# Norms' rows on SyncE's queue in scans 1 to 3, and an earlier, denser gather of half 0 in the second expert layer

## The chip, the cores and the metric

One core of one Trainium2 chip runs the whole program. The metric is the device time of one execution in microseconds (us), lower is better. It was measured three times before the change; one more execution was profiled.

## The reference, cut to what matters

A macaron block over x of shape (4, 512, 256), all float32:

```python
x = x + 0.5 * ffn(layernorm(x))          # expert layer 1: 64 experts, top 8 of each token
x = x + mamba(layernorm(x))              # 4 sequences, 64 heads, state 128 x 8
x = x + 0.5 * ffn(layernorm(x))          # expert layer 2, the same weights
```

```python
# ffn: probs = softmax(x @ Wr.T); w, idx = top_k(probs, 8); w = w / sum(w)
#      out[t] = sum over the 8 experts of w * ((silu(x @ Wg[e]) * (x @ Wu[e])) @ Wd[e])
# mamba, per sequence and head: B = rmsnorm(x @ WB.T, Bn_w) + bias, C = rmsnorm(x @ WC.T, Cn_w) + bias
#      (rmsnorm over 128 features), both turned by rope(cumsum(theta * dt)); then the scan
#      h = alpha h + beta B_prev x_prev + gamma B x;  y = C h;  out = (y * silu(z)) @ Wout.T
```

## The kernel before, in words

The program is written engine by engine, with its waits on semaphores by hand: each engine works through its own list in order, and a wait holds up everything behind it on that engine. Its stages are: expert layer 1 for all 2048 tokens; scans 0 and 1 (sequences 0 and 1); the routing of tokens' half 0 for expert layer 2; scans 2 and 3, in one loop body that is run twice; expert layer 2, which routes half 1 and then does all blocks.

**A scan** (`prep_*`, then `pairs_*`, `tail_*`) takes the 64 heads as 32 pairs, one pair a turn, four turns to an iteration (`turn_pe`, `turn_act`, `turn_pool`, `turn_dve`, `turn_sp`, with j the turn in the iteration). The engines run pairs in a pipeline: in turn n TensorE projects pair n + 3 (`A_pe`, line 64, three products of split float32) and pair n + 2's angles (`T_pe`), sums the squares for the norm (`ss_pe`, L1217), does pair n - 2's outputs (`Y_pe`, L1411 and L1413), pair n - 1's Gram tiles (`G_pe`, L1347), transposes (`tr_pe`, L1356) and states (`K2_pe`, L1387). ScalarE evicts the projections (`A_act`, L1226 and L1228), the transposes (`K_act`, L1362), and VectorE scales, turns and scans (`F_dve1` L1271, `F_dve3` L1295, `T_dve1` L1168 and L1171, `K_dve2` L1396).

The rms norm's factors are made for two pairs at once, in the odd turns (RG; 15 times a scan, and once more in `prep_act`): ScalarE takes the root of eight rows of sums (`R_act`, L1235), which lie on 8 partitions of 512. For a cheap reciprocal they are spread to 128 partitions of 32 by a transfer within SBUF of 16 KB, issued from ScalarE's own queue: `R_rows_act`, L1242, `rc_in<-decay_t`. It waits for the root and for the last reciprocal, and `K_act` stands right behind it on ScalarE. VectorE takes the reciprocal (`R_dve`, L1247, between `F_dve1` and `F_dve3`), SyncE stores it to DRAM and broadcasts it (`R_sp2`, `R_sp3`).

SyncE's list in a turn (`turn_sp`): rows dt and end for pair n + 2, the angle weights of pair n + 3 (256 KB), the B and C weights of pair n + 4 (1 MB), then row al for pair n + 2, then in odd turns the two steps of the norm. In scan 0 the weights come raw from the input and ScalarE also stores their split form for the later scans.

**Expert layer 2** (`blocks_*`, c = 1) runs 192 blocks of 128 token slots, each for one expert, all engines block by block. Blocks 0 to 31 and 96 up are full or late blocks, 32 to 95 one for each expert. When half 0's results have landed, GpSimd gathers, for each tile t of 128 tokens and each k of 8, the 128 rows of that choice (`gather_pool`, L511, one indirect transfer of 128 KB for each (t, k), 64 for a half), into a ring of four buffers: tile u may start when tile u - 4 is summed (`e_cm`). Half 0's transfer i = 8 t + k also waits until block `paced(i)` has got through VectorE's gate product (`e_hh`, L648). VectorE sums the choices with their weights (`combine_dve`, L522 and L525), transfer i of half 0 behind block `combined(i)`, those for which that is 192 or more after the last block; after that half 1 is gathered and summed, all of it at the end. The first gather waits for as many landed groups of four blocks as half 0's routing needs (`e_land`; SyncE counts group q at its step 4 q + 12).

Of the kernel before, what the change touches and what calls it, by code (L numbers as in the profile page):

```python
# [19 lines left out]
NE, NI, TOPK = 64, 96, 8  # L20
TT = SEQ // P
RT = SG * TT
NH2 = BATCH // SG
NRB = 2 * NE
LB = NRB + NE
HEAD = NE // 2
# [6 lines left out]
NP = NH // 2  # L33
# [35 lines left out]
def build(nc, x_in, w_gu, w_down, w_router, w_att, w_x, w_z, w_dtl, w_dth, a_log, w_out, bias_in, norm_w_in,  # L69
          rank_in, ident_in, cst_in, out):  # L70
    with ExitStack() as ctx:
# [49 lines left out]
        with ExitStack() as ffn_ctx:  # L121
# [106 lines left out]
        e_xgT, e_xe, e_gu, e_sl, e_hh, e_hTm, e_hT, e_dn, e_ys = (  # L228
            ev(n) for n in "e_xgT e_xe e_gu e_sl e_hh e_hTm e_hT e_dn e_ys".split())
# [265 lines left out]
        def gather_pool(e, g, t):  # L495
            h, v = g % NH2, GI[g]
            if t == 0:
                done = g // NH2 * LB
                e.wait_ge(e_land.sem, e.value_load(need[0:1, NE // 4 + h:NE // 4 + h + 1], min_val=e_land.at((done + HEAD + NE) // 4),
                                                   max_val=e_land.at((done + LB) // 4)))  # L500
                e.nop(nofuse=True)
                scattered(e, 0, g // NH2)
                e.wait_ge(e_mt.sem, e_mt.at((g // NH2 + 1) * NH2 * 3 * TOPK))
            u = v * RT + t
            if u >= RING:
                e.wait_ge(e_cm.sem, e_cm.at((u - RING + 1) * TOPK))
            for k in range(TOPK):
                c = (h * RT + t) * TOPK + k
                if h == 0:
                    e.wait_ge(e_hh.sem, e_hh.at(g // NH2 * LB + min(paced(t * TOPK + k), LB - 1)))  # L510
                e.indirect_dma_start(yk[u % RING][k], None, yd[0:NRB * P, :] if h == 0 else yd, bass.IndirectOffsetOnAxis(idx[:, c:c + 1], 0)).then_inc(a_yk[u % RING * 2 + k * 2 // TOPK].sem, 16)  # L511

        def combine_dve(e, g, t, k):
# [27 lines left out]
        START, LATE = 110, 10  # L541
        part = lambda n: n - HEAD if HEAD <= n < HEAD + NE else None
        listed = lambda n: n if n < HEAD else n - NE
        paced = lambda i: START + 4 * i // 3
        combined = lambda i: max(NRB + i, paced(i)) + LATE

        def blocks_pe(e, c):
            B = c * LB
# [92 lines left out]
        def blocks_dve(e, c):  # L641
            B = c * LB

            def hidden(n):
                e.wait_ge(e_sl.sem, e_sl.at(B + n + 1))
                if B + n >= 2:
                    e.wait_ge(e_hTm.sem, e_hTm.at(B + n - 1))
                e.tensor_tensor(hh[n % 2][:, :], sg[n % 2][:, :], gub[n % 2][:, NI:NI2], ALU.mult).then_inc(e_hh.sem, 1)  # L648

            def hidden_rows(n):  # L650
                e.wait_ge(e_hTm.sem, e_hTm.at(B + n + 1))
                if B + n >= 2:
                    e.wait_ge(e_dn.sem, e_dn.at(B + n - 1))
                e.tensor_copy(hT[n % 2][:, :], hTb[n % 2][0:NI, 0:P]).then_inc(e_hT.sem, 1)

            for n in range(LB + BACK):
                if n < LB:
                    hidden(n)
                if 0 <= n - BACK < LB:
                    hidden_rows(n - BACK)  # L660
                if 4 <= n < 4 + 3 * TOPK:
                    match_dve(e, NH2 * c + 1, 1, n - 4)
                for i in range(RT * TOPK):
                    if n == combined(i) and n < LB:
                        combine_dve(e, NH2 * c, i // TOPK, i % TOPK)
            for t in range(RT):
                for k in range(TOPK):
                    if combined(t * TOPK + k) >= LB:
                        combine_dve(e, NH2 * c, t, k)
                token_dve(e, NH2 * c, t)  # L670

# [254 lines left out]
        def prep_act(e, b):  # L926

            for i in range(2 if is_first(b) else 0):
                wb_high_act(e, i, i, None)
                th_high_act(e, i, i, None)  # L930
            e.wait_ge(e_p1.sem, e_p1.at(b + 1))
            parts = ((sp_e[0:NH, 0, :], W[0][0:NH, :]), (tok(sp_e, 1), steps_of(0)), (tok(sp_e, 2), steps_of(1)))
            for s in range(2):
                ins = e.activation(lamk[:, s], tail_of(s), ACT.Sigmoid)
            ins.then_inc(e_p3.sem, 1)
            for o, i in parts:
                ins = e.activation(o, i, ACT.Abs)
            ins.then_inc(e_pc.sem, 1)
            A_act(e, b * NP, 0, [0])
            e.wait_ge(e_pc.sem, e_pc.at(6 * b + 1))  # L940
            e.activation(hm(sp_e), hm(sp_e), ACT.Exp, scale=-1.0)
            e.activation(tm(sp_e), tm(sp_e), ACT.Exp, scale=-1.0).then_inc(e_pc.sem, 1)
            e.activation(neg_a[:, :], neg_a[:, :], ACT.Exp).then_inc(e_pc.sem, 1)
            A_act(e, b * NP, 0, [1])
            e.wait_ge(e_pc.sem, e_pc.at(6 * b + 3))
            e.activation(neg_a[:, :], neg_a[:, :], ACT.Copy, scale=-1.0).then_inc(e_pc.sem, 1)
            e.wait_ge(e_pu.sem, e_pu.at(b + 1))
            e.activation(hm(sp_l), hm(sp_u), ACT.Ln)
            e.activation(tm(sp_l), tm(sp_u), ACT.Ln).then_inc(e_pc.sem, 1)
            A_act(e, b * NP, 0, [2, 3])  # L950
            e.wait_ge(e_pc.sem, e_pc.at(6 * b + 5))
            e.wait_ge(e_p6.sem, e_p6.at(b + 1))
            e.activation(alpha, dth, ACT.Exp, scale=neg_a[:, 0:1]).then_inc(e_pc.sem, 1)
            A_act(e, b * NP + 1, 1, [0, 1])
            A_act(e, b * NP + 1, 1, [2, 3])
            R_act(e, b * (NP // 2))
            R_rows_act(e, b * (NP // 2))
            e.wait_ge(e_p5.sem, e_p5.at(b + 1))
            src = W[2][CL:P, :].rearrange("p (k a q) -> p k q a", k=NC, a=2)
            e.activation(decay_t[CL:P, :, :, :], src, ACT.Copy).then_inc(e_p3.sem, 1)  # L960
            if is_first(b):
                wb_high_act(e, 2, 0, 1)
# [77 lines left out]
        def wb_load_sp(e, b, q, j):  # L1040
            if is_first(b):
                e.wait_ge(e_wbs.sem, e_wbs.at(q))
                e.nop(nofuse=True)
                e.dma_start(wb_raw[:, :], pair_of(w_att, q)[:, 0:BCW]).then_inc(a_wbr.sem, 16)
            else:
                e.dma_start(wb[j % 2][:, :, :].bitcast(F32), pair_of(watt_dram, q)[:, :, 0:BCW]).then_inc(a_wb[j % 2].sem, 16)
# [73 lines left out]
        def prep_sp(e, b):  # L1120
            e.wait_ge(e_p4.sem, e_p4.at(b + 1))
            e.nop(nofuse=True)
            for a in range(2):
                r = slice(a * NP, (a + 1) * NP)
                e.dma_start(row_dram[:, a, 0:SEQ], hrow[r, 0:SEQ]).then_inc(a_roww.sem, 16)
                e.dma_start(row_dram[:, a, 2 * SEQ:ROWW], hrow[r, 2 * SEQ:ROWW]).then_inc(a_roww.sem, 16)
                for kp in range(2):
                    dst = row_dram[:, kp, SEQ + a * (SEQ // 2):SEQ + (a + 1) * (SEQ // 2)]
                    s4 = hrow[r, SEQ:2 * SEQ].rearrange("p (t k c) -> p t k c", t=TT, k=2)
                    e.dma_start(dst.rearrange("q (t c) -> q t c", t=TT), s4[:, :, kp, :]).then_inc(a_roww.sem, 16)  # L1130
            e.wait_ge(a_roww.sem, a_roww.at(8 * (b + 1)))
            e.nop(nofuse=True)
            dt_sp(e, 0, 0)
            al_sp(e, 0, 0)
            R_sp2(e, b * (NP // 2), 0)
            dt_sp(e, 1, 1)
            R_sp3(e, b * (NP // 2), 0)
            end_sp(e, 0, 0)
            al_sp(e, 1, 1)
            end_sp(e, 1, 1)  # L1140
# [93 lines left out]
            e.wait_ge(a_r1.sem, a_r1.at(gm))  # L1234
            e.activation(stdr, SSB[0:36, :], ACT.Sqrt, scale=1.0 / NS, bias=eps_nm[0:36, 0:1]).then_inc(e_sr.sem, 1)  # L1235

        def R_rows_act(e, gm):
            e.wait_ge(e_sr.sem, e_sr.at(gm + 1))
            e.nop(nofuse=True)
            e.wait_ge(e_rc.sem, e_rc.at(gm))  # L1240
            e.nop(nofuse=True)
            e.dma_start(rc_in[:, :], stdr[NORM_ROWS, :].rearrange("r (c w) -> r c w", w=32)).then_inc(a_r1.sem, 16)  # L1242
# [236 lines left out]
        def turn_act(e, b, it, first, last):  # L1479

            N, Q, NB = b * NP + it * UN, it * UN, NP // UN
            for j in range(UN):
# [8 lines left out]
                    T_act2(e, n + 1, j + 1)  # L1491
                if RG:
                    R_act(e, gm + 1)
                    R_rows_act(e, gm + 1)
                if K:
                    K_act(e, p, jp, 0, 0)
                if last and j >= 2:
# [67 lines left out]
        def turn_sp(e, b, it, first, last):  # L1565

            N, Q, NB = b * NP + it * UN, it * UN, NP // UN
            for j in range(UN):
# [16 lines left out]
                if not last:  # L1585
                    e.wait_ge(e_pj.sem, e_pj.at(4 * (n + 3)))
                    e.nop(nofuse=True)
                    if not is_first(b):
                        wb_load_sp(e, b, q + 4, j)
                if not (last and j >= 2):  # L1590
                    e.wait_ge(e_D.sem, e_D.at(n + 1))
                    e.nop(nofuse=True)
                    al_sp(e, q + 2, j + 2)
# [329 lines left out]
```

## Time and profile before

| | us |
|---|---|
| median of 3 runs | 3418.41 (3412.65 to 3425.39) |
| the profiled execution | 3423.88 |
| its span (what the profile covers) | 3422.1 |

| stage, us from the span's start | TensorE busy | VectorE busy | granted clock |
|---|---|---|---|
| scan 0, 605 to 1165 | 494.92 of 560 | 488.64 | 0.96 |
| scan 1, 1184 to 1740 | 516.09 of 556 | 463.26 | 0.97 |
| scan 2, 1803 to 2357 | 518.42 of 554 | 450.86 | 0.98 |
| scan 3, 2404 to 2916 | 482.42 of 512 | 432.82 | 0.97 |
| expert layer 2 up to its last block, 2960 to 3326 | 290.52 of 366 | 135.83 | 0.88 |
| its tail, 3326 to 3418 | 8.80 of 92 | 41.04 | 0.53 |

How to read rows: PE is TensorE, PEld its weight loads, DVE VectorE, ACT ScalarE, POOL GpSimd, SP SyncE; ACTq, SPq and POOLq are the issuing queues. Times start at the span's start. In a timeline row stand start, duration, engine, line, what is written from what, the count, and in brackets how long the engine was idle before it and what it then waited for. The granted clock 1.00 is 2.4 GHz, 0.50 is 1.2 GHz.

### The profile page before, as it was taken

How to read it: one execution, taken by the hardware profiler on the slowest of the kernel's cores; microseconds unless marked ns; L12 is line 12 of the kernel's file. 1: busy time of each engine (PE TensorE's matmuls, PEld its weight loads, DVE VectorE, ACT ScalarE, POOL GpSimd, SP SyncE). 2: the span in 40 equal slices, each digit the busy share in tenths (PEclk: the TensorE clock that was granted, in tenths of full speed). 3: DMA queues.
4: the chain of work that ended last, by engine and by line, in shares of the span. 5: the costliest groups of instructions: out<-in, count | busy, mean ns of one | idle time of the engine just before them, and what ended most of it. 6: DMA issues, size and time to landing. Idle time of an engine off the chain costs nothing.

```text
span 3422.1 us, 83947 instructions
## 1 busy us (share of the span) xinstructions
PE 2807.0 (82%) x28752; PEld 2121.9 (62%) x28752; DVE 2326.7 (68%) x3926; ACT 1817.7 (53%) x3740; POOL 1501.9 (44%) x1354
## 2 busy tenths in 40 slices
PE   4229997789999789999867999998899998449980
PEld 3118885466666557776655767776677776348870
DVE  5205344799999478888855899894798987333354
ACT  1006654576776166667515777763677774126550
POOL 2460045344444344454401666661465664330256
PEclk7559998899999799999979999999999998669995
DMA  9737896556665256555304666651666662547883
GB/s 389 235 126 229 255 291 201 168 183 197 203 201 181 75 166 172 165 158 161 104 1 144 170 175 180 176 143 58 170 175 172 180 166 77 215 145 252 270 286 112
DMA packets 315371, 609.75 MB, mean 178 GB/s; under 512 B 59152, under 2 KB 163728, under 8 KB 314128
## 3 DMA queue, kind: packets, MB, share of 16 engines
q1 hardware_dynamic: 265824, 500.50, 48.8%
q0 software_dynamic: 24576, 67.14, 6.2%
q10 hardware_dynamic: 24752, 39.33, 3.1%
q8 instruction: 120, 1.97, 0.2%
q14 instruction: 99, 0.81, 0.1%
HBM read 446.25 MB, written 159.51 MB: 177 GB/s over the span
## 4 chain that ended last, share of the span: by engine, by line
PE 55%; DVE 11%; ACT 9%; issue 8%; DMA 6%; another core or an unknown queue 6%; ACTq 2%; POOL 2%; SPq 1%; DVEq 0%; POOLq 0%
PE bank L64 22%; PE bank L572 6%; PE bank L1217 4%; PE bank L1347 3%; PE bank L1387 3%; PE bank L1413 2%; PE bank L1411 2%; PE bank L563 2%; DMA xh<-xd 2%; ACT btr L1362 2%; PE cs_sn L586 2%; DVE cum L1171 2%; ACT L1235 2%; PE bank L586 2%
## 5 line engine op out<-in xcount | busy, mean ns | idle before, releaser
L64 PE MATMUL bank<-xh,wb 128*128 128x512 f32 x2048 | 678.2, 412 | 89.1 <-ACT btr L1362 55.9
L64 PEld LDWEIGHTS bank<-xh,wb 128*128 128x128 f32 x2048 | 367.9, 190 | 206.2 <-ACT btr L1362 75.1
L1226 ACT ACTIVATE xbc<-bank,norm_w 128x512 f32<-128x512 f32 x512 | 350.9, 685 | 234.4 <-PE bank L64 228.0
L1303 POOL TENSOR_TENSOR rot<-rot,tmp 128x512 f32<-128x512 f32 x256 | 330.4, 1290 | 234.3 <-DVE tmp L1295 234.3
L64 PE MATMUL bank<-xl,wb 128*128 128x512 f32 x1024 | 406.7, 397 | 0.0
L572 PE MATMUL bank<-wgu,xgT 128*128 (+1 forms) x1536 | 328.8, 338 | 93.3 <-issue 85.4
L648 DVE TENSOR_TENSOR hh<-sg,bank 128x96 f32<-128x96 f32 x384 | 97.7, 254 | 423.9 <-ACT sg L622 248.3
L1315 POOL TENSOR_TENSOR sq<-cst,rho 128x512 f32<-128x512 f32 x128 | 133.6, 1043 | 495.8 <-DVE xbc L1271 273.8
L1295 DVE SCALAR_TENSOR_TENSOR rot<-xbc,bias,cs_sn 128x1024 f32<-128x1024 f32 x256 | 325.7, 1272 | 8.6 <-DVE xbc L1271 6.7
L1304 POOL TENSOR_TENSOR rot<-rot,tmp 128x512 f32<-128x512 f32 x256 | 330.5, 1291 | 0.0
L1295 DVE SCALAR_TENSOR_TENSOR tmp<-xbc,bias,cs_sn 128x1024 f32<-128x1024 f32 x256 | 326.4, 1275 | 0.0
L1320 POOL TENSOR_TENSOR xc<-xc,sq 128x512 f32<-128x512 f32 x128 | 163.5, 1277 | 352.3 <-DVE xwp L1282 352.3
L1271 DVE TENSOR_TENSOR xbc<-xbc,rr_bc 128x1024 f32<-128x1024 f32 x256 | 308.7, 1246 | 4.7 <-DMA rr_bc<-rr_dram 2.8
L572 PEld LDWEIGHTS bank<-wgu,xgT 128*128 128x128 f32 x1536 | 250.3, 197 | 98.7 <-issue 97.4
L1228 ACT ACTIVATE sq<-bank 128x512 f32<-128x512 f32 x512 | 303.6, 593 | 4.6 <-PE bank L1217 3.6
L1217 PE MATMUL bank<-sq,cst 128*32 128x512 f32 x1024 | 245.2, 599 | 31.7 <-ACT sq L1228 31.0
L1362 ACT ACTIVATE btr<-bank 128x512 f32<-128x512 f32 x256 | 140.5, 595 | 243.8 <-PE bank L1356 242.9
L1413 PE MATMUL bank<-st,rot 128*64 128x16 f32 x3584 | 243.0, 214 | 0.0
L1413 PEld LDWEIGHTS bank<-st,rot 128*64 128x64 f32 x3584 | 230.4, 144 | 0.0
L64 PEld LDWEIGHTS bank<-xl,wb 128*128 128x128 f32 x1024 | 193.8, 189 | 47.8
L1411 PEld LDWEIGHTS bank<-x1p,sq 128*64 128x64 f32 x2048 | 134.3, 142 | 130.8 <-issue 117.1
L616 ACT ACTIVATE xgT<-bank 128x256 f32<-128x256 f32 x384 | 146.1, 380 | 129.9 <-issue 65.6
(293 smaller groups left out, 5849.6 us busy)
## 6 DMA issues: line engine op xcount, KB each, us to landing
wb<-watt_dram SPq DMA_DIRECT2D x96, 1024.0 KB
rr_bc<-rr_dram SPq DMA_DIRECT2D x128, 512.0 KB, 6.5
yd<-ys SPq DMA_DIRECT2D x96, 512.0 KB
wd<-w_down SPq DMA_DIRECT2D x384, 96.0 KB
dt_bc<-row_dram SPq DMA_DIRECT2D x256, 128.0 KB
al_bc<-row_dram SPq DMA_DIRECT2D x256, 128.0 KB
watt_dram<-wb ACTq DMA_DIRECT2D x29, 1024.0 KB, 5.3
xd<-xg SPq DMA_DIRECT2D x12, 2048.0 KB, 23.2
```

The costliest lines, as they stand in the source:

```text
L64: ins = e.matmul(dst, a, m, start=start and c == 0, stop=stop and c == n - 1, skip_group_check=not (start and stop))
L572: ins = e.matmul(gub[n % 2][:, 0:NI2], xgT[n % 3][:, k, :], w, start=k == 0, stop=k == KD - 1)
L1217: ins = e.matmul(SSB[32 * ty:32 * ty + 32, :], one_hot[:, first:first + 32], sq4[:, 2 * ty + eo, :], start=j % 2 == 0 and eo == 0, stop=j ...
L1226: e.activation(xbc[j % 4][:, i, :], of(i)[:, :], ACT.Copy, scale=norm_w[:, i:i + 1])
L1228: e.activation(sq4[:, i, :], of(i)[:, :], ACT.Square).then_inc(e_X.sem, 1)
L1271: e.tensor_tensor(both, both, r.unsqueeze(1).to_broadcast([P, 2, SEQ]), ALU.mult).then_inc(dst.sem, 1)
L1295: ins = e.scalar_tensor_tensor(o[:, 2 * ty:2 * ty + 2, :], X[:, i, :].unsqueeze(1).to_broadcast([P, 2, SEQ]), bias_of(i), cs_sn[:, :, :], ...
L1303: e.tensor_tensor(R[:, 2 * ty, :], R[:, 2 * ty, :], tmp[:, 2 * ty + 1, :], ALU.subtract)
L1304: ins = e.tensor_tensor(R[:, 2 * ty + 1, :], R[:, 2 * ty + 1, :], tmp[:, 2 * ty, :], ALU.add)
L1362: e.activation(btr[:, eo, :], XBANK[x][:, :], ACT.Copy).then_inc(e_bt.sem, 1)
L1411: e.matmul(o, m1[:, (a * TT + t) * CL:(a * TT + t + 1) * CL], c4(x1p[j][:, :])[:, a * TT + t], start=True, stop=True)
L1413: ins = e.matmul(y[CL:P, k, w:w + PW].rearrange("p (a d) -> p a d", a=2), R[:, 2 + eo, CL * k:CL * k + CL], hist[:, eo, :, :, k], start=eo ...
```

## The change

Two edits. In scans 1 to 3 the 16 KB transfer of the norm's rows leaves ScalarE's list and is issued from SyncE's, behind the weights and ahead of row al (in the preparation: behind the eight stores of the rows and ahead of the wait for them); scan 0 stays as it was. In expert layer 2, half 0's gather gets another pace: transfer i from block 104 + i on instead of 110 + 4 i / 3; in expert layer 1 the pace stays.

```diff
-        paced = lambda i: START + 4 * i // 3
-        combined = lambda i: max(NRB + i, paced(i)) + LATE
+        paced = lambda c, i: START + 4 * i // 3 if c == 0 else HEAD + NE + 8 + i
+        combined = lambda c, i: max(NRB + i, paced(c, i)) + LATE
...
@@ prep_act
             R_act(e, b * (NP // 2))
-            R_rows_act(e, b * (NP // 2))
+            if is_first(b):
+                R_rows(e, b * (NP // 2))
...
@@ prep_sp, behind the stores of the rows
+            if not is_first(b):
+                R_rows(e, b * (NP // 2))
             e.wait_ge(a_roww.sem, a_roww.at(8 * (b + 1)))
...
-        def R_rows_act(e, gm):
+        def R_rows(e, gm):
             e.wait_ge(e_sr.sem, e_sr.at(gm + 1))
             e.nop(nofuse=True)
             e.wait_ge(e_rc.sem, e_rc.at(gm))
...
@@ turn_act
                     R_act(e, gm + 1)
-                    R_rows_act(e, gm + 1)
+                    if is_first(b):
+                        R_rows(e, gm + 1)
...
@@ turn_sp, behind the load of the B and C weights
+                if RG and not is_first(b):
+                    R_rows(e, gm + 1)
                 if not (last and j >= 2):
                     e.wait_ge(e_D.sem, e_D.at(n + 1))
```

Here NRB is 128, HEAD 32, NE 64, START 110, LATE 10; `combined` comes out as 138 + i in both versions wherever it is below 192.

## Rows read from the trace of the kernel before

**Rows 1.** The page: the chain that ended last, shares by engine.

```profile
PE 55%; DVE 11%; ACT 9%; issue 8%; DMA 6%; another core or an unknown queue 6%; ACTq 2%; POOL 2%; SPq 1%; DVEq 0%; POOLq 0%
```

**Rows 2.** Busy time by stretch, steady turns of scan 1: length, engines, PEclk, DMA share, GB/s.

```profile
1316.40:1642.90 326.50, 313.22 (x4095) 230.55 (x4094) 293.21 (x375) 224.17 (x396) 161.46 (x133) 1.00 0.59 164
```

**Rows 3.** The same view, L1235 alone (table load and root), steady turns of scans 1 to 3.

```profile
1316.40:1642.90 326.50, 21.64 (x22) 1.00 0.59 164
1908.70:2263.60 354.90, 23.60 (x24) 1.00 0.62 173
2467.60:2822.80 355.20, 23.60 (x24) 1.00 0.62 173
```

**Rows 4.** Timeline of TensorE: the first projection behind the transposes, even and odd turn.

```profile
1569.88 0.51 PE L64 MATMUL bank<-xh,wb 128*128 128x512 f32 x1 [0.25 <-ACT btr L1362]
1584.79 0.50 PE L64 MATMUL bank<-xh,wb 128*128 128x512 f32 x1 [0.72 <-ACT btr L1362]
```

**Rows 5.** Timeline of ScalarE in that odd turn.

```profile
1582.54 0.68 ACT L1235 ACTIVATE decay_t<-bank,eps_nm 36x512 f32<-36x512 f32 x1
1583.36 0.62 ACTq L1242 DMA_DIRECT2D rc_in<-decay_t  x1
1584.14 1.09 ACT L1362 ACTIVATE btr<-bank 128x512 f32<-128x512 f32 x2 [0.92 <-PE bank L1356]
```

**Rows 6.** Timelines of ScalarE and VectorE: the rows' issue and their reciprocal, three odd turns.

```profile
1345.86 0.62 ACTq L1242 DMA_DIRECT2D rc_in<-decay_t  x1
1351.97 0.35 DVE L1247 RECIPROCAL rc<-rc_in 128x32 f32<-128x32 f32 x1 [2.02 <-DMA rc_in<-decay_t]
1375.96 0.64 ACTq L1242 DMA_DIRECT2D rc_in<-decay_t  x1
1589.23 0.35 DVE L1247 RECIPROCAL rc<-rc_in 128x32 f32<-128x32 f32 x1 [1.78 <-DMA rc_in<-decay_t]
2555.98 0.62 ACTq L1242 DMA_DIRECT2D rc_in<-decay_t  x1
2559.99 0.35 DVE L1247 RECIPROCAL rc<-rc_in 128x32 f32<-128x32 f32 x1
2585.34 0.62 ACTq L1242 DMA_DIRECT2D rc_in<-decay_t  x1
```

**Rows 7.** The view of tile rc_in: idle time of its engine before it, us, times.

```profile
  DMA rc_in<-decay_t: 53.1, 36
```

**Rows 8.** Timeline of SyncE's issues ahead of and in that odd turn.

```profile
1580.83 0.57 SPq L1046 DMA_DIRECT2D wb<-watt_dram  x1
1581.83 1.19 SPq L1146 DMA_DIRECT2D al_bc<-row_dram  x2
```

**Rows 9.** Busy time by stretch in that odd turn; the last column is GB/s.

```profile
1579.00:1586.00 7.00, 6.28 (x127) 4.74 (x124) 6.19 (x11) 4.55 (x7) 2.53 (x3) 1.00 0.67 215
1584.00:1585.00 1.00, 0.28 (x2) 0.21 (x2) 0.84 (x3) 0.86 (x2) 0.00 (x0) 1.00 1.07 406
1586.00:1589.20 3.20, 3.20 (x42) 2.49 (x42) 1.45 (x2) 2.71 (x6) 1.04 (x1) 1.00 0.17 48
```

**Rows 10.** Timeline of TensorE: the preparation of scan 2.

```profile
1847.81 0.50 PE L64 MATMUL bank<-xh,th 128*128 128x512 f32 x1 [1.65 <-ACT decay_t L960]
```

**Rows 11.** Timeline of GpSimd: half 0's last transfer, half 1's first and seventeenth.

```profile
3325.37 0.94 POOL L511 DMA_INDIRECT sq<-yd,idx  x1 [0.31 <-issue]
3326.61 0.95 POOL L511 DMA_INDIRECT keep<-yd,idx  x1 [0.30 <-issue]
3347.07 0.94 POOL L511 DMA_INDIRECT xc<-yd,idx  x1 [0.30 <-issue]
```

**Rows 12.** Timeline of VectorE: half 0's tile 6 finished, half 1's tile 5 begun.

```profile
3331.82 1.00 DVE L525 SCALAR_TENSOR_TENSOR ex<-sq,w,ex 128x256 f32<-128x256 f32 x2
3383.89 0.35 DVE L522 TENSOR_SCALAR lg<-xt,w 128x256 f32<-128x256 f32 x1 [1.35 <-issue]
```

**Rows 13.** Busy time by stretch, L648 alone: blocks before and beside the gather.

```profile
3086.50:3190.40 103.90, 18.34 (x73) 1.00 0.79 251
3198.40:3323.40 125.00, 20.83 (x82) 0.99 0.92 294
```

More of the change, by code:

```diff
@@ L509, in gather_pool @@
                 if h == 0:
-                    e.wait_ge(e_hh.sem, e_hh.at(g // NH2 * LB + min(paced(t * TOPK + k), LB - 1)))
+                    e.wait_ge(e_hh.sem, e_hh.at(g // NH2 * LB + min(paced(g // NH2, t * TOPK + k), LB - 1)))
                 e.indirect_dma_start(yk[u % RING][k], None, yd[0:NRB * P, :] if h == 0 else yd, bass.IndirectOffsetOnAxis(idx[:, c:c + 1], 0)).then_inc(a_yk[u % RING * 2 + k * 2 // TOPK].sem, 16)
@@ L663, in blocks_dve @@
                 for i in range(RT * TOPK):
-                    if n == combined(i) and n < LB:
+                    if n == combined(c, i) and n < LB:
                         combine_dve(e, NH2 * c, i // TOPK, i % TOPK)
@@ L667, in blocks_dve @@
                 for k in range(TOPK):
-                    if combined(t * TOPK + k) >= LB:
+                    if combined(c, t * TOPK + k) >= LB:
                         combine_dve(e, NH2 * c, t, k)
```

## The prediction, made before the changed kernel was run

> **What bounds the kernel now.** I read the page first, for the chain that ended last: TensorE carries 55% of it, VectorE 11%, ScalarE 9%, GpSimd 2% [rows 1]. Both edits lie at the joints of that chain, so I then took the two places by stretch and by timeline.
>
> In the steady turns of a scan TensorE is busy 313.2 of 326.5 us at a granted clock of 1.00, that is the 2.4 GHz level [rows 2]. The root's line stands twice in two turns (its table load and itself), so its count gives the period of two turns: 326.5/11 = 29.68 us, 354.9/12 = 29.58, 355.2/12 = 29.60; over all 35 it is 29.62 [rows 3]. Two things limit it. One is TensorE itself: where VectorE's reciprocal waited for nothing, one issue of the rows follows the other after 2585.34 - 2555.98 = 29.36 us. In that time TensorE idles about a microsecond, behind the evicted transposes: 0.25 us in even turns, 0.72 in odd ones [rows 4]. The other is a circle through the norm's rows: issue, landing, reciprocal, rotation, states, projections, angles, root, next issue. At 1345.86 the reciprocal came 6.11 us after the issue and the next issue 30.10 us after it, so the rest of the circle is 23.99 us [rows 6]. The period is then the larger of 29.36 and 23.99 + landing; 29.62 speaks for a mean landing of 5.6 us. The reader is to see that a landing over 5.4 us costs its full excess and one below it nothing; VectorE's whole wait there, 53.1 us in 36 places [rows 7], is mostly slack of VectorE.
>
> Why 16 KB take 6 us: SyncE has just issued a megabyte of weights, and then row al, 2 x 128 KB [rows 8]. From 1579 to 1589.2 the engines moved 7 x 215 + 3.2 x 48 = 1659 KB, which is all that was issued there (1655 KB: end, th, wb, al and the rows). After 1586 only 154 KB came, and still the reciprocal began at 1589.23 [rows 6, 9]: the rows arrive with the last of the backlog, although they have a queue to themselves.
>
> In expert layer 2 a block takes 103.9/73 = 1.42 us without the gather and 125.0/82 = 1.52 beside its 62 transfers [rows 13]: 0.134 us of delay per transfer. After the last block GpSimd issues all of half 1, 64 transfers of some 1.25 us (1.24 from the first row to the second, 20.46/16 = 1.28 to the third) and little else [rows 11], and the kernel ends with their sums.
>
> **The change part by part.**
> *ScalarE, odd turns.* The transfer's issue and its two waits stand between root and evicted transposes, 1583.22 to 1584.14, 0.62 us of it the issue [rows 5]. Without it the eviction starts when its first half is transposed, as in even turns, and TensorE's idle time falls from 0.72 to 0.25: its floor becomes 29.36 - 0.47 = 28.89 us. A second limit on this would be the root itself; it ends at 1583.22, 0.9 us before the eviction does begin, so 0.47 fits.
>
> *SyncE, odd turns.* It is free of the weights' issue at 1581.40 and would wait for the root until 1583.22, issue some 0.6 us, and let al go at about 1584.0 instead of 1581.83 [rows 5, 8]. Nobody waits: al serves the turn after next, and SyncE's next issue is behind the reciprocal, 5 us later. I cost it at nothing; were al needed at once it would be 2 us of VectorE in each odd turn.
>
> *The landing.* The rows now stand in SyncE's queue behind the weights, as they come today, but ahead of al. Al's 262 KB at the 406 GB/s of the loaded stretch are 0.65 us [rows 9]; at the 215 of the whole stretch 1.2 us, and if the order in a queue is no matter nothing. I take 0.65, the row nearest to the moment. Landing 5.6 - 0.65 = 4.95, circle 28.94, and since landings scatter (6.11, 5.87, 4.01 in rows 6) the larger of the two limits lies a little over both: 29.03. That saves 0.59 us in 35 turn pairs, 20.7 us; the ten other pairs of the 45, at the ends of the scans, take the floor's 0.47 each, 4.7 us.
>
> *Preparation, scans 1 to 3.* There ScalarE's next item behind the transfer holds TensorE, which waits 1.65 us [rows 10]; 0.6 us of it goes, three times: 1.8 us. SyncE issues the rows behind its stores, and the wait for these comes later than the rows' issue; I cost that at nothing, 0.6 us three times if wrong.
>
> *The gather.* The new pace says block 104, but the gate of landed results is later: by the reference's own routing of the second layer half 0 fills 34 whole blocks, so 25 groups must have landed, and SyncE counts the 25th at its step 108. From there one transfer a block, 32 of them to about block 140. Then the ring rules: tile 4 needs tile 0 summed, which `combined` puts behind block 145, and tiles 5, 6 and 7 follow at 153, 161 and 169. A tile takes 8 x 1.25 = 10 us, seven blocks, so half 0 is gathered at about block 176 instead of 2 us after the last one. Half 1 needs 40 landed groups (94 blocks, step 168) and, for its tiles 0 and 1, the sums of half 0's tiles 4 and 5, behind blocks 177 and 185: 16 transfers go beside the last blocks. Its tile 2 needs tile 6, whose last two choices are summed after the blocks, until 3331.82 + 1.00 = 3332.8 [rows 12]. So half 1's seventeenth transfer goes at about 3333.0 instead of 3347.07 [rows 11], 14.1 us earlier, and the rest follows at 1.25 us each; the sums wait for it, and `combined` leaves VectorE's order as it is. The price: 18 more transfers run beside blocks, 18 x 0.134 = 2.4 us (0 to 7 for bounds, the latter if a denser gather costs three times as much). Gain 11.7 us.
>
> **Sum.** 20.7 + 4.7 + 1.8 + 11.7 = 38.9 us. The profiled execution took 3423.88 (span 3422.1), 5.5 above the median of the runs, so I take the sum off the median: 3418.4 - 38.9 = 3379.5, forecast 3380. Its own range: if order in the queue gives 1.2 us instead of 0.65 all 45 pairs reach 28.89, 45 us in all; if it gives 0.3, 28 us; with the runs' own spread 3366 to 3394.
>
> **Rivals.**
> *B, the landing stays at 5.6 us.* For it: an extra queue didn't help the rows either. Against it: al no longer goes ahead. Then only pairs below the crossing gain, 4.7 us and some 3 in the others, and 1.8 + 11.7 elsewhere: 21 us, 3397. The Trainium skill, DMA: Bandwidth & Descriptors, section "Issuing engines are not separate DMA queues", says that transfers from any issuing engine share the same 16 engines and that the issuer changes only sequencer time; by that rule B is the result.
>
> *C, the rows land later, the other side.* On their own queue they may overtake part of the megabyte, on SyncE's they can't. Price: all of it at 406 GB/s would be 2.6 us, half of it 1.3; in 35 pairs 45 us slower, less the 18 us of the other terms: 3445. It decides from half a microsecond of extra landing (18/35). Against it: with a queue of their own they come with the last bytes already [rows 9]. The Trainium skill, same page, section "Queues, rings and completion order", has each DMA engine turn between the queues that have work, packet by packet; by that rule C is the result. The trace does not agree in this turn: 6 us for 16 KB is no alternation with the weights.
>
> *D, the tail does not move.* VectorE's last three tiles, from 3383.89 on, take over 11 us each, more than GpSimd's 10 [rows 12]; if VectorE runs at that pace for all eight tiles, they end where they end now. For it: the idle time ahead of that row names no transfer but issue. Against it: tiles 2 to 4 do wait for transfers at GpSimd's pace. Then only the scans' 27 us: 3391.
>
> **Chances.** Forecast 0.66, B 0.14, D 0.12, C 0.08. A difference of 0.5%, 17 us, is about what can be told from none here. The forecast and D are past it, B lies near it and falls to "same" in half of its cases: faster 0.80, same 0.12, slower 0.08. The range reaches from 3362 (the best sum and the runs' spread) to 3402, over B, and leaves out C.
>
> **What would show it.** In odd turns the idle time ahead of the projections is 0.25 us as in even ones; the root's count gives 28.9 to 29.1 us for two turns; VectorE's wait for the rows falls well below 53 us though TensorE's period shrinks; the rows' reciprocal comes about 5 us after an SPq issue. In expert layer 2 half 1's first transfer goes near block 177 and its seventeenth some 9 us after the last block. I am wrong if the period stays at 29.6 (B), if the reciprocal comes 6.5 us or more after the issue (C), or if the time from the last block to the end stays at some 94 us (D).

## The result and the profile after: the scans gain as forecast, the expert blocks lose more

The changed kernel takes 3431.78 us (median of 42 runs) against 3425.26 us (42 runs of the kernel before beside them): a ratio of 1.0022, interval 1.0013 to 1.0030. It is a little slower. The forecast, 3380 us and faster, was wrong. Of all executions behind the numbers below one, of the later version `rows_only`, ran at a granted clock of 0.625 and took 4310.81 us; the ratios leave it out.

Two parts of the forecast came as worked out. The root's line alone, over the same 35 pairs of turns as [rows 3] (columns: length, busy time with count, PEclk, DMA share, GB/s):

```profile
1316.10:1635.30 319.20, 21.64 (x22) 1.00 0.61 168
1898.00:2247.00 349.00, 23.60 (x24) 1.00 0.63 176
2447.80:2795.70 347.90, 23.60 (x24) 1.00 0.63 176
```

These are 1016.1 us instead of 1036.6, a period of 1016.1/35 = 29.03 us. The timeline of an odd turn shows SyncE's issues [rows 8], TensorE's projection [rows 4] and VectorE's reciprocal [rows 6]:

```profile
1577.46 0.69 SPq L1245 DMA_DIRECT2D rc_in<-decay_t  x1
1578.40 1.20 SPq L1149 DMA_DIRECT2D al_bc<-row_dram  x2
...
1578.43 0.73 PE L64 MATMUL bank<-xh,wb 128*128 128x512 f32 x2 [0.25 <-ACT btr L1365]
...
1582.03 0.35 DVE L1250 RECIPROCAL rc<-rc_in 128x32 f32<-128x32 f32 x1 [0.47 <-DMA rc_in<-decay_t]
```

and the view of tile `rc_in` the wait over the whole kernel [rows 7] (us, times):

```profile
  DMA rc_in<-decay_t: 26.6, 27
```

The idle time behind the evicted transposes is 0.25 us in the odd turn too; the rows stand ahead of al and are used 1582.03 - 1577.46 = 4.57 us after their issue instead of 5.87; the wait for them has halved.

The loss is in expert layer 2. By stretch, VectorE's `hh` alone (one per block), first the kernel before, from block 96 to 191 and from there to the end:

```profile
3179.10:3323.40 144.30, 24.14 (x95) 0.99 0.90 289
3323.40:3422.10 98.70, 0.00 (x0) 0.54 0.40 123
```

and after:

```profile
3153.10:3355.60 202.50, 24.15 (x96) 0.86 0.69 219
3355.60:3435.60 80.00, 0.00 (x0) 0.54 0.37 118
```

| stretch | before | after | difference |
|---|---|---|---|
| up to block 96 | 3179.1 | 3153.1 | -26.0 |
| blocks 96 to 191 | 144.3 | 202.5 | +58.2 |
| last block to the end | 98.7 | 80.0 | -18.7 |
| span | 3422.1 | 3435.6 | +13.5 |

These are two single executions; the medians of 42 lie 6.5 us apart, and single ones of either kernel scatter over 24 and 31 us.

Beside the gather the DMA share and the bytes per second fall (0.90 to 0.69, 289 to 219): it isn't the memory that is full. GpSimd's timeline shows what is new, the first transfer, a transfer inside the ring's first release, and the first of half 1:

```profile
3173.39 0.97 POOL L511 DMA_INDIRECT keep<-yd,idx  x1 [162.11 <-DVE hh L648]
...
3242.22 0.95 POOL L511 DMA_INDIRECT keep<-yd,idx  x1 [15.61 <-DVE xn L525]
3243.47 0.95 POOL L511 DMA_INDIRECT keep<-yd,idx  x1 [0.30 <-issue]
...
3321.59 0.94 POOL L511 DMA_INDIRECT keep<-yd,idx  x1 [11.32 <-DVE lg L525]
```

By the time the landed blocks let the gather start, at block 109, its waits for the blocks from 104 on are satisfied, and by the time the ring frees a tile its eight blocks are past: the transfers go out in runs, ten at 3173 and then six times eight, 1.25 us apart with hardly a gap ("<-issue": GpSimd waits for nobody). In each run of eight only two or three blocks pass in 10 us instead of seven.

What happens in a run, in steps of 2 us through the first (TensorE, weight loads, VectorE, ScalarE, GpSimd, PEclk, DMA share, GB/s):

```profile
3174.00:3176.00 2.00, 2.00 (x15) 1.78 (x14) 0.80 (x3) 0.91 (x4) 1.39 (x3) 1.00 0.87 206
3176.00:3178.00 2.00, 2.00 (x15) 1.82 (x14) 0.29 (x1) 0.70 (x2) 1.70 (x2) 1.00 0.94 304
3178.00:3180.00 2.00, 0.95 (x5) 0.31 (x3) 0.00 (x0) 0.18 (x2) 1.39 (x3) 1.00 0.68 211
3180.00:3182.00 2.00, 0.65 (x4) 0.66 (x5) 0.54 (x2) 0.52 (x2) 1.59 (x2) 1.00 0.50 143
3182.00:3184.00 2.00, 1.26 (x5) 0.50 (x3) 0.00 (x0) 0.00 (x0) 1.49 (x2) 0.55 0.42 125
```

The run begins at 3173.39; for some 5 us, four transfers, TensorE still issues 15 matmuls in 2 us, then five or four. The granted clock is still 1.00 from 3178 to 3182, while TensorE is busy 1.6 of 4 us, and falls to the 1.2 GHz level only behind that: the low clock (0.86 on average in these blocks) comes after the standstill and does not begin it. What the engines wait for, in the timeline of the same run:

```profile
3181.35 0.91 PE L572 MATMUL bank<-wgu,xgT 128*128 x4 [2.25 <-issue]
...
3184.18 0.38 ACT L616 ACTIVATE xgT<-bank 128x256 f32<-128x256 f32 x1 [2.49 <-remote]
...
3184.71 0.94 POOL L511 DMA_INDIRECT xt<-yd,idx  x1 [0.30 <-issue]
...
3187.75 0.25 ACT L622 ACTIVATE sg<-bank 128x96 f32<-128x96 f32 x1 [3.18 <-remote]
```

The gate's matmuls (L572) end at 3182.26 and the Silu (L622) that takes them starts at 3187.75, with ScalarE idle for 3.18 us ahead of it, 2.1 us after GpSimd's last transfer of the run had ended. In the program this Silu waits for TensorE's matmuls and for VectorE's product of two blocks before, which was done at 3175.71, and for no transfer. So the hand-over, from the end of one engine's work to the start of the next engine's, is what comes late. The profile names no releaser it knows ("remote"), and TensorE's wait is put down to "issue".

### The profile page after: what moved, and what is told of

Same layout as the page of the kernel before. It is cut to its first block, busy times and chain, and to the rows that moved or that the text cites. A ratio compares the mean times of both kernels' runs of the same rounds, so it can differ in the third digit from the quotient of the medians.

```text
span 3435.6 us, 83925 instructions
## 1 busy us (share of the span) xinstructions
PE 2830.6 (82%) x28752; PEld 2137.0 (62%) x28752; DVE 2326.5 (68%) x3926; ACT 1817.1 (53%) x3740; POOL 1495.5 (44%) x1354
## 4 chain that ended last, share of the span: by engine, by line
PE 61%; DVE 9%; ACT 7%; another core or an unknown queue 7%; issue 6%; DMA 5%; POOL 2%; ACTq 1%; SPq 1%; DVEq 0%; POOLq 0%
PE bank L64 22%; PE bank L572 6%; PE bank L1220 5%; PE bank L1350 4%; PE bank L1414 3%; PE bank L1416 3%; PE bank L1390 3%; PE bank L563 2%; PE cs_sn L586 2%; ACT btr L1365 2%; PE bank L1359 2%; PE bank L586 2%; DMA xh<-xd 2%; DMA xg<-xd 1%
## 5 line engine op out<-in xcount | busy, mean ns | idle before, releaser
L572 PE MATMUL bank<-wgu,xgT 128*128 (+1 forms) x1536 | 339.4, 346 | 118.8 <-issue 91.6
L648 DVE TENSOR_TENSOR hh<-sg,bank 128x96 f32<-128x96 f32 x384 | 97.7, 254 | 472.4 <-ACT sg L622 269.0
L572 PEld LDWEIGHTS bank<-wgu,xgT 128*128 128x128 f32 x1536 | 258.5, 202 | 127.7 <-issue 126.8
```

Of the source, the lines that this page charges most:

```text
L572: ins = e.matmul(gub[n % 2][:, 0:NI2], xgT[n % 3][:, k, :], w, start=k == 0, stop=k == KD - 1)
```

## Experiments

Ratios are to the kernel before, run beside each kernel on the same chip, with their 95% intervals. Theory "runs": unbroken runs of the gather's transfers hold the hand-overs back. Rival "count": each transfer beside a block has a price, and there are 80 of them now instead of 62.

**The two edits apart.** `rows_only` takes the old pace in both layers, `gather_only` leaves the rows on ScalarE.

```diff
 rows_only:    paced = lambda c, i: START + 4 * i // 3
 gather_only:  paced as changed, R_rows_act as in the kernel before
```

> The norms' rows on SyncE in scans 1 to 3, the gather at the pace of before in both expert layers. Theory 'runs' (unbroken runs of gather transfers stall the blocks of expert layer 2; the scans gained as forecast): 26 us less than the kernel before (a ratio of 0.992), expert layer 2's blocks 96 to 191 back at 144 to 146 us, the time from the last block to the end at 98 us. If moving the rows had itself slowed expert layer 2, the blocks would still take about 200 us and the kernel would lie within 10 us of the kernel after.

> The rows as in the kernel before, the new pace of the gather in expert layer 2. Theory 'runs': blocks 96 to 191 take some 200 us instead of 144, the end comes 18 us sooner after the last block, in all 38 to 42 us slower than the kernel before (ratio 1.011 to 1.012). If the two edits harm each other only together, it would be 12 us faster, as I had forecast for this edit.

`rows_only`: 3395.75 us against 3420.72, ratio 0.9928 (0.9904 to 0.9952). `gather_only`: 3456.73 us, 1.0110 (1.0083 to 1.0136), 36 us slower where 38 to 42 were expected. Blocks 96 to 191 of the two:

```profile
3146.50:3290.90 144.40, 24.16 (x95) 1.00 0.90 288
```

```profile
3175.70:3375.30 199.60, 24.13 (x95) 0.89 0.70 222
```

Each edit does by itself what it does in the pair. The rows gain 25 us, the gather loses more than that.

**Which part of the rows' move pays.** `rows_behind_al` issues them behind al instead of ahead of it.

```diff
 (on rows_only)
-                if RG and not is_first(b):
-                    R_rows(e, gm + 1)
                 if not (last and j >= 2):
...
                     al_sp(e, q + 2, j + 2)
+                if RG and not is_first(b):
+                    R_rows(e, gm + 1)
```

> The kernel rows_only with one change: in the odd turns of scans 1 to 3 SyncE issues al's 2 x 128 KB first and the norms' rows behind them. Forecast's term (al's 256 KB in front are 0.65 us of landing): the landing goes back to some 5.6 us, the period of two turns from 29.05 to 29.5 us, 35 x 0.45 = 16 us slower than rows_only, some 10 us faster than the kernel before. Rival 'issue only' (all of the gain is ScalarE's freed time, the order in SyncE's queue is no matter): within 4 us of rows_only.

3408.21 us against 3411.75, ratio 0.9996 (0.9981 to 1.0011), where some 10 us less than the kernel before were expected: nothing that can be told from none is left of the gain. The root's line over the 35 pairs, and the wait for the rows:

```profile
1310.30:1636.00 325.70, 21.62 (x22) 0.99 0.59 164
1900.10:2255.20 355.10, 23.58 (x24) 0.99 0.62 173
2456.90:2809.90 353.00, 23.58 (x24) 1.00 0.62 174
```

```profile
  DMA rc_in<-decay_t: 50.8, 37
```

1033.8 us against 1015.3 in `rows_only` (320.6 + 347.5 + 347.2): 18.5 us, 16 were expected. The rival "issue only" falls. What ScalarE's freed time is worth alone, 1036.6 - 1033.8 = 2.8 us, can't be told from none: `gather_only`, `runs_of_8` and `runs_of_4` below, whose scans are those of the kernel before, take 1032.5, 1032.5 and 1039.1 us for the same pairs. The landing binds, and 256 KB in front of 16 KB decide it: the rows are issued at most 0.1 us later behind al than ahead of it (0.22 to 0.26 us after the root's end in the mean of a scan, 0.16 ahead), but used 5.17 us after their issue instead of 4.47 (means over the 35 pairs; 5.35 in the kernel before). ScalarE's freed time does show behind al too, in pairs of 28.89 to 28.98 us where the landing is short (29.32 and more in the kernel before); the late landings take it back. So both limits of the prediction had to come down. Al held back with the rows left on ScalarE was not run; by the floor of 29.36 us it would be worth at most (29.62 - 29.36) x 35 = 9 us, an estimate.

**Same number of transfers, other grouping.** Both start from the kernel before; in expert layer 2 the 8, or 4, transfers of a group wait for one block.

```diff
-  ... min(paced(t * TOPK + k), LB - 1) ...
+  ... min(paced(together(g // NH2, t * TOPK + k)), LB - 1) ...
+  together = lambda c, i: i if c == 0 else i // 8 * 8 + 4     # runs_of_4: i // 4 * 4 + 2
```

> The kernel before with one change: in expert layer 2 the eight transfers of a tile wait for one and the same block, so that they are issued as one run of eight; 64 transfers over the same 82 blocks as before, same mean rate, same order of the sums. Theory 'runs': each run of eight costs some 5.7 us (10 us in which three blocks pass instead of seven), 7 runs beside blocks, less the 7.5 us that 56 transfers cost before: 30 to 35 us slower (ratio 1.009 to 1.010). Rival 'count' (each transfer beside a block has its price, however it is grouped; the change lost because 80 instead of 64 went beside blocks): within 4 us of the kernel before.

> As runs_of_8, but four transfers wait for one block, in runs of four with a pause of a block or so between: the same 64 transfers over the same 82 blocks. Theory 'runs' with a price that rises with the length of the run (0.13 us per transfer in runs of one to three, 0.29 in runs of three to five at one per block, 0.92 in runs of eight): 64 x 0.15 to 0.3 us above the 0.13, at most 12 us slower than the kernel before. If any run that isn't broken by a wait cost the same per transfer, 0.92, it would be the 46 us of runs_of_8. Rival 'count' is at 0, within 4 us.

`runs_of_8`: 3466.36 us against 3420.72, ratio 1.0138 (1.0106 to 1.0171), 46 us slower, more than the 30 to 35 expected. `runs_of_4`: 3420.46 us against 3411.75, 1.0018 (1.0004 to 1.0033), 6 us slower by the ratio. Blocks 96 to 191, first in runs of eight, then of four:

```profile
3168.10:3355.70 187.60, 24.15 (x96) 0.89 0.69 219
```

```profile
3176.30:3325.50 149.20, 24.14 (x96) 1.00 0.87 279
```

The same transfers over the same blocks cost 43 us more in eights and 5 more in fours: "count" falls. The price is that of a run's later half, as the 2 us steps showed. With 95 blocks at the 1.42 us of a block without gather [rows 13], 134.9 us, the price of one transfer beside blocks is (187.6 - 134.9)/58 = 0.91 us in eights, (149.2 - 134.9)/61 = 0.23 in fours and (202.5 - 134.9)/80 = 0.85 in the changed kernel; the kernel before had (144.3 - 134.9)/62 = 0.15.

**The changed kernel without its runs, in two ways.** `one_per_block` lets nothing go in a group; `spaced` leaves the changed pace and puts a pause behind each transfer.

```diff
 one_per_block:
+  paced = lambda c, i: START + 4 * i // 3 if c == 0 else START + i + 4 * (i >= 32)
+  if h == 0 or g // NH2 == 1 and t < 2:      # half 1's first two tiles wait for blocks 178 to 191
+      ... min(paced(g // NH2, (h * RT + t) * TOPK + k), LB - 1) ...
 spaced, behind each transfer of half 0 in layer 2:
+  e.memset(pause[:, :], 0.0).then_inc(e_pause.sem, 1)      # 128 x 640
+  e.wait_ge(e_pause.sem, e_pause.at(t * TOPK + k + 1))
```

> The kernel after with another pace in expert layer 2: half 0's transfers from block 110 one per block (tiles 0 to 3 at 110 to 141, tiles 4 to 7 at 146 to 177), and half 1's first two tiles also one per block, 178 to 191; nothing is let go in a group. 78 transfers beside blocks, nearly as many as in the kernel after. Theory 'runs': a wait on a block between two transfers breaks the run, so each costs the 0.13 us of the kernel before: blocks 96 to 191 in 148 us, the end some 17 us sooner after the last block, 26 + 15 = 41 us faster than the kernel before, 3384. Rival 'count': 78 x 0.7 us, blocks in some 195 us, within 10 us of the kernel before. A result between, some 0.4 us per transfer, would say that a gap of 0.2 us does not break a run.

> The kernel after, with a GpSimd memset of 2.5 KB a partition behind each transfer of half 0 in expert layer 2, waited for before the next, some 0.7 us of pause each. Groups of eight are still let go together by the ring, but are no longer issued back to back. Theory 'runs, by their being unbroken': about 2 us a transfer as in the kernel before, the 64 take all the blocks from 108 on, blocks 96 to 191 in 145 to 155 us, no transfers of half 1 beside blocks, the time of rows_only within 8 us (3390 to 3404). If it is the letting go in groups, however spaced, or the count: blocks 96 to 191 in over 180 us, slower than the kernel before.

`one_per_block`: 3385.03 us against 3420.72, ratio 0.9896 (0.9863 to 0.9928). `spaced`: 3384.21 us against 3411.75, 0.9911 (0.9888 to 0.9934); its number of microseconds lies below the expected ones since the kernel before took less in that comparison, the 27.5 us of gain are the 25.0 of `rows_only` and 2.5 more. Against what I expected, half 1's first 16 transfers were not all left for the end: they went from block 187 on in one run, six of them ahead of the last block's product. Blocks 96 to 191, `one_per_block` and then `spaced`, and GpSimd's timeline in the latter:

```profile
3148.60:3306.20 157.60, 24.05 (x95) 0.99 0.88 279
```

```profile
3150.30:3300.10 149.80, 24.11 (x95) 0.99 0.90 286
```

```profile
3199.28 0.95 POOL L514 DMA_INDIRECT xc<-yd,idx  x1 [0.27 <-POOL pause L516]
3200.23 0.65 POOL L516 MEMSET pause<- 128x640 f32 x1
```

79 transfers beside blocks cost 157.6 - 134.9 = 22.7 us, 0.29 each, where 80 in runs cost 67.6. That is more than the 0.13 I expected: at one per block the transfers still follow each other without a gap in groups of up to four, where in the kernel before they did in groups of up to three, and mostly singly. In `spaced` the ring still frees eight at a time; with 0.65 us of memset and 0.27 of wait between two transfers the blocks run nearly as before. A pause is enough, and it needs no wait for a block.

**Is it what the transfers move?** `after_plain` replaces layer 2's indexed transfers by plain ones of the same shape on the same queue.

```diff
-  e.indirect_dma_start(yk[u % RING][k], None, yd..., IndirectOffsetOnAxis(idx[:, c:c + 1], 0))...
+  e.dma_start(yk[u % RING][k], yd[(t * TOPK + k) * P:(t * TOPK + k + 1) * P, :])...
```

> The kernel after, with the gather of expert layer 2 left without its indices: each of its 128 transfers is a plain one of GpSimd's queue, of 128 consecutive rows of 1 KB into the same buffer, let go by the same waits. What it gathers is not what the tokens need. It tells what in a run it is that stalls the blocks. If it is the landing bytes or packets (the same 128 KB in 128 rows each): blocks 96 to 191 in over 180 us, as in the kernel after. If it is GpSimd's work on indexed transfers: 138 to 150 us, and the total falls by more than 50 us since the tail's issues are also shorter.

3358.93 us against 3411.75. Blocks 96 to 191:

```profile
3143.70:3297.10 153.40, 24.18 (x96) 0.98 0.89 288
```

Eight transfers go out in 4.3 us (first row below), denser than the indexed ones, and the blocks take 153.4 us instead of 202.5 (138 to 150 expected). So neither the bytes nor the packets that land make the standstill. The first run of this version is longer than 5 us: ten transfers and, after 0.23 us, one more. The hand-overs stay in time at its end (the gate's matmuls end at 3170.65, the Silu starts at 3170.69), and where TensorE stands later it waits for a landing that the profile names:

```profile
3163.78 4.34 POOL L514 DMA_DIRECT2D keep<-yd  x8 [160.92 <-DVE hh L651]
3168.08 1.11 POOL L514 DMA_DIRECT2D xt<-yd  x2
3169.41 0.54 POOL L514 DMA_DIRECT2D xt<-yd  x1 [0.23 <-DVE hh L651]
...
3169.81 0.84 PE L575 MATMUL bank<-wgu,xgT 128*128 x4
...
3170.69 0.25 ACT L625 ACTIVATE sg<-bank 128x96 f32<-128x96 f32 x1 [0.30 <-PE bank L575]
...
3179.74 0.44 PE L566 MATMUL bank<-ident,xh 128*128 128x128 f32 x2 [3.29 <-DMA xh<-xd]
```

So eleven plain transfers in 6.2 us do not do what five indexed ones do. Whether a plain run of 10 us would, no run here shows. The Trainium skill, DMA: Bandwidth & Descriptors, section "SWDGE vs HWDGE vs iDMA", says that GpSimd's transfers, direct and indexed, have their descriptors written by software into rings in the on-chip memory; here the two kinds differ by 49 us, so what they share there does not explain the standstill by itself.

**Versions that beat both.** `early_sums` lets VectorE sum half 0 ten blocks behind its transfers; `rows_all_scans` is `one_per_block` with the rows on SyncE in scan 0 too; `pause_by_four` is `early_sums` with a pause behind every fourth transfer.

```diff
 early_sums (on one_per_block):
+  paced = lambda c, i: START + 4 * i // 3 if c == 0 else START + i
+  combined = lambda c, i: max(NRB + i if c == 0 else 0, paced(c, i)) + LATE
+  if h == 0 or g // NH2 == 1 and t < 3:
 rows_all_scans (on one_per_block; the preparation likewise, and ScalarE's issue goes):
-  if RG and not is_first(b):
+  if RG:
...
 pause_by_four (on early_sums):
+  if g // NH2 == 1 and (h == 0 or t < RING) and k % 4 == 3:   # memset and wait as in spaced
```

> one_per_block with VectorE's sums of half 0 in expert layer 2 ten blocks behind their transfer (from block 120) instead of from block 138 on, so that the ring holds nothing back: half 0's 64 transfers at blocks 110 to 173, half 1's first 18 at 174 to 191, all one per block. 4 more transfers beside blocks at the price of one_per_block, 0.29 us each, and 4 fewer of 1.25 us behind them: 4 us less than one_per_block, 40 us faster than the kernel before (ratio 0.988). If the fewer gaps let the runs grow (there is no pause at blocks 142 to 145 any more), the price rises towards the 0.9 us of runs of eight and it would be slower than one_per_block by 10 us or more.

> one_per_block with the norms' rows on SyncE's queue in scan 0 too. If scan 0 is bound as the other scans are: a quarter of 26 us more is gained, some 8 us less than one_per_block. If SyncE in scan 0 stands behind waits for the weights' splitting (its queue holds loads and stores of them there), the rows go late and scan 0 is slower by 1 us or more per pair of turns, 15 us or more in all.

> early_sums with a GpSimd memset of 0.65 us, waited for, behind every fourth transfer of half 0 and of half 1's first four tiles in expert layer 2. In early_sums GpSimd issued 18 transfers in a row around the last block, VectorE then stood 9.53 us for a hand-over that came when the run ended, and GpSimd 11.91 us for VectorE's sums. Theory 'runs': with no more than four in a row the blocks 96 to 191 take about 150 us instead of 157.4, GpSimd's wait ahead of half 1's fifth tile falls from 11.9 us to 5 or less, less some 4 us of pauses behind the blocks: 10 us less than early_sums, a ratio to the kernel before of 0.987 or 0.988. If the wait stays at 11 us and the blocks at 157, it is not the unbroken run that holds the hand-overs back, and the pauses only cost: some 4 us more than early_sums.

> one_per_block once more, beside pause_by_four on the same chip, so that the two can be compared: a ratio to the kernel before of 0.988 to 0.992, 5 to 8 us above pause_by_four by theory 'runs'.

`early_sums`: 3385.65 us against 3417.34, ratio 0.9906 (0.9886 to 0.9925), no gain over `one_per_block`: its blocks took 157.4 us as expected, but its tail lost what they won. GpSimd issued 18 transfers in a row around the last block; VectorE then stood for a hand-over until the run ended, and GpSimd for VectorE's sums:

```profile
3326.87 0.94 POOL L511 DMA_INDIRECT sq<-yd,idx  x1 [0.30 <-issue]
...
3329.12 0.42 DVE L539 TENSOR_TENSOR xs<-xs,bank 128x256 f32<-128x256 f32 x1 [9.53 <-remote]
...
3339.72 0.94 POOL L511 DMA_INDIRECT keep<-yd,idx  x1 [11.91 <-DVE xn L525]
```

With the pauses both waits go; VectorE's first token, GpSimd's transfer at the same place, and blocks 96 to 191:

```profile
3301.43 0.42 DVE L545 TENSOR_TENSOR xs<-xs,bank 128x256 f32<-128x256 f32 x1 [1.38 <-issue]
...
3320.45 0.95 POOL L514 DMA_INDIRECT keep<-yd,idx  x1 [0.27 <-issue]
```

```profile
3143.90:3298.40 154.50, 24.04 (x95) 1.00 0.89 285
```

`pause_by_four`: 3371.13 us against 3410.41, ratio 0.9880 (0.9856 to 0.9905), the fastest; `one_per_block` beside it 3380.32 us, 0.9908 (0.9882 to 0.9933), 9 us more in medians. The intervals overlap; the two waits that went are the evidence for the cause. The blocks fell to 154.5 us only, not to 150. `rows_all_scans`: 3387.95 us, 0.9914 (0.9894 to 0.9933), not told apart from `one_per_block`. Both of its conditions show in the trace: in scan 0 SyncE issues the rows 2.6 us after the root in the mean (ScalarE 0.13), the early periods of two turns grow to as much as 35.5 us and the last ten fall to 30.5 to 31.2, from 31.05 and more. From the second root to the last it takes 441.5 us, 437.5 to 439.4 in eight others: no gain, and a loss of a few us at most.

## Why the prediction was wrong, point by point

*The scans* were right: 29.62 to 29.03 us per pair as forecast, 20.5 us for the 20.7. The mechanism is shown too: the landing, through al's place. Where nothing holds them up pairs take 28.89 to 28.98 us, the forecast floor. The landing itself was taken a little high (5.6 us inferred, 5.35 measured as the mean of the 35 pairs); its change was nearly right (0.65 forecast, 5.35 - 4.57 = 0.78 measured). That 29.03 came out to the hundredth is luck: the same scans differ by 6.6 us in the four profiled executions that leave them as they were, 0.19 us per pair. The preparation gained 0.8 us instead of 0.6, as TensorE's wait shows [rows 10]:

```profile
1837.94 0.73 PE L64 MATMUL bank<-xh,th 128*128 128x512 f32 x2 [0.85 <-ACT decay_t L961]
```

In all 26.0 us up to block 96 for 27.2. *Rival B* and the page's rule behind it (the Trainium skill, DMA: Bandwidth & Descriptors, "Issuing engines are not separate DMA queues") said that the issuer is no matter; the issuer alone was indeed worth nothing that stands out of the scatter, but the rows' place in the order of the queue 18.5 us. *Rival C* did not occur: the landing got shorter. The prediction's reading of the turn at 1583, no alternation with the weights, is too strong, though: in the packet records of that turn 102 of the rows' 136 packets moved from 1585.95 to 1586.5, beside SyncE's, and the rest at 1587.75 to 1588.72, with SyncE's last. Of the 5.87 us the first 2.6 passed before any packet moved, so the long landing does not exclude that the queues take turns.

*The tail* was right in kind and nearly in size: half 1's first transfer went at block 178 (177 forecast), its seventeenth 8.5 us after the last block (9 forecast), and the time behind the last block fell by 18.7 us instead of 14.1. *Rival D* did not occur.

*The failed step* is the price of the gather: "18 more transfers run beside blocks, 18 x 0.134 = 2.4 us (0 to 7 for bounds, the latter if a denser gather costs three times as much)". It measured 58 us. The grouping stood in my own working: the ring frees whole tiles behind blocks 145, 153, 161 and 169, "A tile takes 8 x 1.25 = 10 us, seven blocks"; and I priced the transfers with a mean from a gather in which no more than three went in a row until block 190. The mean held for transfers between which GpSimd waits. `runs_of_8` shows the step alone: the old number of transfers, the old rate, 43 us. The upper bound was wrong for the same reason: it scaled the mean.

The row that prices a run did stand in the trace of before, at the head of expert layer 2, and I had not read it. There GpSimd scatters half 1's tokens with 64 indexed transfers in one unbroken run, and blocks 0 to 4 run beside it: VectorE's `hh` by stretch, then the first and the last of these transfers, and the gate's matmuls of block 2 with the Silu that takes them.

```profile
2968.30:3047.30 79.00, 1.27 (x5) 0.52 0.31 109
```

```profile
2957.07 0.99 POOL L493 DMA_INDIRECT xd<-xt,idx  x1 [65.25 <-DVE idx L454]
...
2969.38 0.82 PE L572 MATMUL bank<-wgu,xgT 128*128 x4
...
2990.97 0.25 ACT L622 ACTIVATE sg<-bank 128x96 f32<-128x96 f32 x1 [10.11 <-remote]
...
3036.95 0.96 POOL L493 DMA_INDIRECT xd<-xt,idx  x1 [0.30 <-issue]
```

Five blocks take 79.0 us instead of 7.1, with the same late hand-overs, and again 1.42 us each soon after the run has ended. That is 71.9/64 = 1.12 us for a transfer in a run, eight times the 0.134; with it, as an estimate, the 58 transfers that now go in runs beside blocks (ten and six times eight) would have cost 65 us. Expert layer 1 begins in the same way, with 78.2 us for its first five blocks. All versions here keep both places; what can be won there was not tried.

*What was not foreseen in the rivals*: none of them let the blocks slow down. That the time lies nearer to C's 3445 us than to the forecast is an accident, since C's mechanism did not occur. The chances were also added up wrongly: by the prediction's own rule faster has 0.66 + 0.12 + 0.07 = 0.85, not 0.80.

## What to carry to other kernels

A gate that frees a group lets a queue issue the group in one run; a price per transfer taken where each one waited does not hold there. Before an issue is moved earlier, look which of its waits will be satisfied already, and count how many then go in a row. Then look in the trace for a place where that many already go in a row beside the same work, in another stage if need be, and take the price from there. A small transfer on which the next step hangs belongs ahead of the bulk on its queue; the place in the queue was worth far more than the engine that issues it.

## What the runs showed of the hardware

When some 5 us had passed in which indexed GpSimd transfers went out in a row beside the blocks (four or five of them in the run at 3173), hand-overs between TensorE, VectorE and ScalarE came microseconds late (ScalarE's 2.49 and 3.18 us of idle time in the rows above, 10.11 us beside the scatter), until the run ended or up to 9 us after; a pause of 0.65 us of memset after each fourth transfer was enough to avoid most of it. A late one, ScalarE's eviction at 3184.18 of what TensorE had transposed by 3179.10, has no part of VectorE in it. Where the delay comes from is not shown. It is not every run: around the end of the blocks of the kernel before, 68 transfers went in a row, the blocks were over 5 us after the first of them, and VectorE's seven sums at 3339.53 took 3.70 us, no longer than elsewhere; from 3384 on they were 1.4 us apart:

```profile
3339.53 3.70 DVE L525 SCALAR_TENSOR_TENSOR xn<-keep,w,xn 128x256 f32<-128x256 f32 x7
...
3386.28 0.48 DVE L525 SCALAR_TENSOR_TENSOR lg<-xt,w,lg 128x256 f32<-128x256 f32 x1 [0.93 <-issue]
3387.67 0.48 DVE L525 SCALAR_TENSOR_TENSOR lg<-xt,w,lg 128x256 f32<-128x256 f32 x1 [0.90 <-DVE lg L525]
```
